# Window attention: the value products placed between the two half-product steps of a group

## The edit

In each group the value burst is issued behind the first step instead of behind the second step. In the third group the transpose of the output, which was ahead of the burst, then comes behind the second step and so behind the burst. No instruction is added or taken away.

```diff
                 def slot(t):
                     for g in range(KC):
                         step(t, 2 * g)
-                        step(t, 2 * g + 1)
-                        if g == 2 and t.F:
-                            turn_out(t)
                         if g == 0 and t.F:
                             values(t.F, t.nF, KC - 1)
                         if g > 0 and t.T:
                             values(t.T, t.nT, g - 1)
+                        step(t, 2 * g + 1)
+                        if g == 2 and t.F:
+                            turn_out(t)
                         if g == 0 and t.P:
                             project_qk(t)
```

## The program it belongs to

```python
attn = jax.nn.softmax(jnp.einsum('whnd,whmd->whnm', qw, kw), axis=-1)
o = jnp.einsum('whnm,whmd->whnd', attn, vw) + lepe      # lepe: 3x3 depthwise convolution of v
```

## Where the time went without the edit

| | |
|---|---|
| median of 3 runs | 6005.08 us (6004.24 to 6016.35) |
| profiled execution | 6016.04 us, its span 6013.9 us |
| TensorE (PE) busy | 5506.1 us, 92% |
| VectorE (DVE) busy | 4564.8 us, 76% |
| ScalarE (ACT) busy | 3739.7 us, 62% |
| GpSimd (POOL) busy | 3681.0 us, 61% |
| row maxima on VectorE (L1105) | 4096 of 683 ns |
| exponentials on ScalarE (L910) | 4096 of 601 ns |
| value products on TensorE (L672) | 8192 of 600 ns |

### Its profile

How to read it: one execution, slowest core, us unless ns; L and a number is a source line. 1 busy time by engine, 2 the same in 40 slices (tenths; PEclk the granted TensorE clock), 3 DMA queues, 4 the chain that set the end, 5 groups by cost and what they waited for, 6 DMA issues and landing times. The chain is left out here.

```text
span 6013.9 us, 112536 instructions
## 1 busy us (share of the span) xinstructions
PE 5506.1 (92%) x31662; PEld 2061.3 (34%) x31662; DVE 4564.8 (76%) x11509; ACT 3739.7 (62%) x8085; POOL 3681.0 (61%) x6550
## 2 busy tenths in 40 slices
PE   5999998987999998969999999969999989899998
PEld 3222333433223333442223324332233334344443
DVE  6888886557888885558888875478888865477776
ACT  5777776336777774356777773367777753355555
POOL 5777775126777772147777761167777741266666
PEclk7999999987999999979999999969999999888899
DMA  3111111122111111122111111121111111111111
GB/s 72 41 40 40 40 40 38 47 60 46 40 40 40 40 40 44 44 62 42 40 40 40 40 32 53 42 65 40 40 40 40 40 39 46 43 46 42 40 45 32
DMA packets 330230, 262.75 MB, mean 44 GB/s; under 512 B 89744, under 2 KB 288208, under 8 KB 329680
## 3 DMA queue, kind: packets, MB, share of 16 engines
q1 hardware_dynamic: 329680, 256.35, 18.6%
HBM read 69.39 MB, written 50.33 MB: 20 GB/s over the span
## 5 line engine op out<-in xcount | busy, mean ns | idle before, releaser
L1105 DVE TENSOR_REDUCE mx<-ps 128x1 f32<-128x512 f32 x4096 | 2543.4, 683 | 399.1 <-PE ps L643 389.1
L910 ACT ACTIVATE work<-ps 128x512 f32<-128x512 f32 x4096 | 2109.1, 601 | 400.3 <-PE ps L635 391.0
L643 PE MATMUL ps<-work 64*128 64x512 f16 x4096 | 1456.1, 389 | 70.3 <-DMA work<-parts 30.6
L635 PE MATMUL ps<-work 64*128 64x512 f16 x4096 | 1348.9, 380 | 0.0
L629 PE MATMUL ps<-work 64*128 64x512 f16 x4096 | 1275.6, 380 | 4.5 <-issue 4.2
L1405 POOL TENSOR_TENSOR cv_acc<-cv_acc,cv_tmp 128x192 f32<-128x192 f32 (+1 forms) x1792 | 1125.3, 628 | 0.0
L1399 POOL TENSOR_SCALAR cv_tmp<-vT,cw 128x192 f32<-128x192 f32 (+1 forms) x2048 | 893.7, 440 | 319.7 <-POOL cv_acc L1405 319.7
L672 PE MATMUL ps<-work,vaug 128*20 128x512 f32 x8192 | 1080.7, 600 | 1.7 <-ACT work L910 1.7
L973 ACT ACTIVATE work<-ps,cols 128x512 f32<-128x512 f32 x512 | 351.8, 687 | 759.4 <-PE ps L762 755.8
L1314 POOL TENSOR_TENSOR lnr<-mv,konst 128x4 f32<-128x4 f32 (+1 forms) x224 | 45.5, 203 | 1038.1 <-DVE mv L1055 1038.1
L643 PEld LDWEIGHTS ps<-work 64*128 64x128 f16 x4096 | 381.0, 94 | 694.5 <-DVE mx L1105 449.3
(11 more groups left out here) (131 smaller groups left out, 7126.7 us busy)
## 6 DMA issues: line engine op xcount, KB each, us to landing
work<-parts SPq DMA_DIRECT2D x4096, 32.0 KB, 2.0
work<-in_x SPq DMA_DIRECT2D x128, 128.0 KB, 2.7
xn_scratch<-work SPq DMA_DIRECT2D x128, 128.0 KB, 2.4
imgT<-xn_scratch SPq DMA_DIRECT2D x128, 128.0 KB, 2.8
imgT<-in_x SPq DMA_DIRECT2D x128, 128.0 KB, 2.7
x_scratch<-imgT SPq DMA_DIRECT2D x128, 128.0 KB, 2.3
att<-x_scratch SPq DMA_DIRECT2D x32, 512.0 KB, 4.3
out<-work SPq DMA_DIRECT2D x32, 512.0 KB, 3.5
```

What stands on the lines that cost most here:

```text
L635: pe.matmul(a_bank(n), units[rows, :], qmax[rows, t.T.q % 2, h, :], start=False, stop=True, tile_position=(HALF * odd, 0), skip_group_chec ...
L643: pe.matmul(v_bank(n), qcat[rows, win.q, mh, P * mi:P * mi + P], kcat[rows, win.q, mh, :], start=True, stop=True, tile_position=(HALF * od ...
L910: act.activation(probs[:, (U * t.nT + u) % PROBS, :], a_bank(n), ACT.Exp).then_inc(s_ae, 1)
L1105: dve.tensor_reduce(mx[:, win.q % 2, odd, 0, unit:unit + 1], v_bank(n), AX.X, ALU.max, negate=True) \
```

## A guess before measuring

The prediction took an exchange of waits between TensorE and VectorE to bound the attention stage. Gaining 0.85 us in each of 256 windows gives 218 us, so 6005 - 218 = 5787 us, range 5690 to 5930.

## Measured

Faster: a run takes 2.7% less time than it did.

| | before | after |
|---|---|---|
| median of 4 runs | 6010.07 us | 5853.92 us (5843.88 to 5859.41) |
| profiled execution | 6016.04 us, span 6013.9 | 5859.41 us, span 5857.4 |
| TensorE busy | 5506.1 us, 92% | 5433.4 us, 93% |
| VectorE busy | 4564.8 us, 76% | 4546.2 us, 78% |
| ScalarE busy | 3739.7 us, 62% | 3744.8 us, 64% |

The kernel is faster: ratio 0.9732 (95% interval 0.9708 to 0.9755), about 156 us. The forecast was 5787 us in a range of 5690 to 5930; the gain is 156 us where 218 us were forecast.

What follows compares the result with a forecast made beforehand.

Steps and rivals of the forecast that it cites:

- the gain of a window: Attention stage: 0.85 us a window taken out of VectorE's 1.35 us of idling, over 256 windows 218 us.
- VectorE's idle 1.35 us: Attention stage: VectorE idles 29.1 us in 21.5 windows, 1.35 us each, waiting for products while the values run.
- VectorE's remaining work, 12.4 us a window: Attention stage: 13.76 - 1.35 = 12.4 us a window, claimed as the floor; uneven extra work keeps some of the wait.
- what a group at 703.09 us lost before its values, 0.46 us: Values reached after 1.84 us instead of 1.38 us; the fourth max product was said to find three banks still unread.
- all 256 windows: Attention stage: 4 images of 64 windows at 13.76 us each, about 3,520 us; each was to gain 0.85 us.
- The point on ScalarE: Last exponential ends some 1.8 us behind the odd step's start, two steps cover 1.4 us; projections and turns cover the rest.
- The slower way that the prediction named: ScalarE late, each burst waits 0.4 us and blocks max products: 0.75 us a window lost, 6197 us; chance of slower 0.09.

## Review

### Why the prediction was right, and where its size was off

The prediction was right in direction and mechanism. It said that TensorE and VectorE waited for each other, because max products arrived four at a time in three banks, and that products arriving two at a time, with the value burst between, would let both run. The main cause of the measured gain is this: TensorE no longer waits for max banks that VectorE has not read. With each of VectorE's maxima taken over half of its bank and the order left as it was, the kernel fell from 6022 to 5799 us; with ScalarE's exponentials halved in the same way it stayed at 6015 us. In the changed kernel the halved maxima make no difference beyond the spread (5848 against 5854 us), so that wait is gone there.

The term that was mis-sized is the gain of a window: 0.85 us in the forecast, a choice between nothing and VectorE's idle 1.35 us, and 13.76 - 13.04 = 0.72 us measured. That it came so near is in part luck, since what sets the gain was not in the sum. The step that failed took VectorE's remaining work, 12.4 us a window, as the floor. In the changed kernel VectorE still idles about 0.76 us a window in front of its maxima, and TensorE does not idle at all: it is busy for all of a 300 us stretch in the middle of the stage. The floor is TensorE's own row of products, and the change made that row longer. Where a step of half products (matmuls on 64 rows) is followed by fp32 work, TensorE takes 0.31 us to the next start in place of 0.22, and the new order does this eight times a window where the old one did it four times. That is 4 x 0.09 = 0.36 us, so that the waits removed were worth about 0.72 + 0.36 = 1.08 us. The timeline of before gives the same without this sum: in one window, from the output's transpose at 712.23 us to the next at 725.99, the starts that come later than these two intervals allow add up to 1.14 us, 0.09 of it behind ScalarE (its copy of the turned maxima, L938) and the rest behind VectorE. Two runs bear the 0.09 us out: one more such place in the old order, with halved maxima, cost 0.10 us a window where nothing hid it; and with halved maxima the old order was 49 us faster than the new one, 0.15 to 0.25 us a window, with small waits still left in it.

The price could be seen in the trace of before. The prediction put what a group at 703.09 us lost before its values, 0.46 us, down to its fourth max product alone. These are the weight loads of that group's third and fourth max products in the kernel before:

```profile
703.89 0.09 PEld L643 LDWEIGHTS ps<-work 64*128 64x128 f16 x1 [0.26 <-DVE att L1132]
...
704.61 0.09 PEld L643 LDWEIGHTS ps<-work 64*128 64x128 f16 x1 [0.61 <-DVE mx L1105]
```

The fourth started some 0.28 us late. The third was 0.14 us late, behind VectorE's last sum of the output (att), which reads a bank of the same three; and 0.09 us was the longer interval to the fp32 values, which the change does not take away but doubles in number.

The Trainium skill's page "TensorEngine Tiling (Array Packing)", section "Tiling Modes", says that a change of tiling mode drains the engine. The steps here use tiles of 64 rows and the fp32 products 128 rows, and the 0.31 us in place of 0.22 agree with that. Whether it is the tiling, the number format or the loading of the fp32 weights was not tried.

The mis-sized gain makes 256 x 0.13 = 33 us of the 62 us that the forecast had too much. A second loss is smaller: the forecast multiplied by all 256 windows. In the last windows of each image there is little work for later windows left, and the bursts wait for ScalarE's copy of the output (1.26 us once) and for exponentials (0.74 us once). The last but one distance between two turns of the output went from 9.70 to 11.58 us. From first to last turn an image gained 40.2 us, where 64 x 0.72 us would be 46 us; in four images that is some 23 us.

The point on ScalarE, that the burst needs its exponentials earlier and that the items between the groups cover it, held in the full windows, and was close. With the output's transpose moved out of one such place (in the new order with halved maxima), the burst started 1.78 us behind the odd step (the prediction had the last exponential end after some 1.8 us), the window grew from 13.03 to 13.30 us and the kernel by 85 us. The slower way that the prediction named, bursts that wait for ScalarE, is therefore real, and in the place tried only this item kept it away.

What the trace of before did not tell is each group's share. Its waits were taken for the groups' own, and the change made in the third group alone was expected to gain 94 us. It lost 0.64% (6057 against 6022 us): that group went from 3.41 to 3.08 us and the next from 3.08 to 3.55. Three steps then stood close together in front of VectorE, and the weight loads of the next group's max products idled 0.33, 0.51 and 0.49 us until VectorE had read.

### What to carry to other kernels

When one engine fills a few banks in lumps and another drains them evenly, spread the fills over the period before looking for a faster reader: the order alone was worth 2.7% here. Then take the floor from the producer's own instruction stream in the new order, with the longer interval at each change of kind counted, and not from the reader's busy time alone. A wait that a trace puts at one place can move to the next place when only that one is mended.

### What the runs showed of the hardware

A pair of half products (64 rows, 512 columns) is followed by the next pair after 0.22 us, and by an fp32 product of 128 rows after 0.30 to 0.31 us, be it a value burst, a projection or a transpose. The clock was granted in full there (1.00). The way back shows no such price: behind a value burst the next start comes after 0.99 us, whether it is a half product (705.43 to 706.42 us in the kernel after) or a projection (704.93 to 705.92 us before).

The weight loads' idle time overstates what TensorE loses. Behind VectorE's maxima it was 16.9 us in 19.4 windows of the changed kernel, 0.87 us a window, while in the full windows the products themselves had no gap.
